# Fewer filler products, chunk 0's norm on VectorE, and experts on pairs of chunks

**Trace summary.** How to read it: one execution, slowest core, us unless ns; L and a number is a source line. 1 busy time by engine, 2 the same in 40 slices (tenths; PEclk the granted TensorE clock), 3 DMA queues, 4 the chain that set the end, 5 groups by cost and what they waited for, 6 DMA issues and landing times.

```text
span 169.6 us, 4275 instructions
## 1 busy us (share of the span) xinstructions
PE 162.7 (96%) x1353; PEld 160.0 (94%) x1353; DVE 131.2 (77%) x583; ACT 88.9 (52%) x249; POOL 50.6 (30%) x85
## 2 busy tenths in 40 slices
PE   7999999999999999999999999999999999999970
PEld 7999999899999999999999999999999999999960
DVE  2766759599998898798888987997679887876452
ACT  3232660394586557635864676478543854364510
POOL 6330623350452604416214053062013511301001
PEclk9999999999999999999999999999999999999996
DMA  3439910000000000000110001000000011000101
GB/s 84 103 85 323 259 34 4 0 0 0 4 4 0 6 0 0 6 0 0 31 37 2 0 0 35 0 0 23 14 2 0 4 33 31 4 0 0 31 4 31
DMA packets 8437, 5.06 MB, mean 30 GB/s; under 512 B 1624, under 2 KB 7904, under 8 KB 8416
## 3 DMA queue, kind: packets, MB, share of 16 engines
q1 hardware_dynamic: 8352, 4.79, 10.2%
q0 software_dynamic: 64, 0.00, 0.0%
HBM read 3.74 MB, written 1.05 MB: 28 GB/s over the span
## 4 chain that ended last, share of the span: by engine, by line
PE 61%; DVE 1%; POOLq 0%; issue 0%; DVEq 0%
PE D L596 28%; PE Z L582 7%; PE Z L583 7%; PE Z L584 7%; PE KR L452 4%; PE AT L452 3%; PE QK L452 2%; PE TV L452 1%; PE AT L449 1%; PE QK L449 1%; DVE res L898 1%; POOLq L37 0%; PE TV L449 0%; DVE stats L632 0%; DVE res L647 0%
## 5 line engine op out<-in xcount | busy, mean ns | idle before, releaser
L596 PE MATMUL D<-w_sb,hid 128*128 128x128 f32 x512 | 67.5, 276 | 0.0
L413 ACT ACTIVATE hid<-Z 128x256 f32<-128x256 f32 x128 | 46.3, 383 | 39.3 <-PE Z L584 39.0
L596 PEld LDWEIGHTS D<-w_sb,hid 128*128 128x128 f32 x512 | 62.1, 192 | 0.0
L898 DVE SCALAR_TENSOR_TENSOR res<-D,gates,res 128x128 f32<-128x128 f32 x128 | 38.8, 345 | 12.4 <-PE D L596 11.5
L582 PE MATMUL Z<-x_hi,w_hi 128*128 128x256 f32 x128 | 42.1, 329 | 0.0
L244 POOL TENSOR_TENSOR rstd<-var_eps,neg_half 128x2 f32<-128x2 f32 (+1 forms) x32 | 25.9, 809 | 39.8 <-DVE var_eps L642 38.9
L583 PE MATMUL Z<-x_lo,w_hi 128*128 128x256 f32 x128 | 36.0, 281 | 0.0
L584 PE MATMUL Z<-x_hi,w_lo 128*128 128x256 f32 x128 | 35.9, 281 | 0.0
L456 PE MATMUL D<-ones 128*128 128x128 f32 x188 | 25.4, 293 | 1.0 <-POOL ones L209 1.0
L456 PEld LDWEIGHTS D<-ones 128*128 128x128 f32 x188 | 24.3, 208 | 1.1 <-POOL ones L209 1.0
L582 PEld LDWEIGHTS Z<-x_hi,w_hi 128*128 128x128 f32 x128 | 24.3, 190 | 0.4 <-issue 0.2
(11 more groups left out here) (105 smaller groups left out, 218.5 us busy)
## 6 DMA issues: line engine op xcount, KB each, us to landing
x_rows<-in_L_attn_x SPq DMA_DIRECT2D x8, 128.0 KB, 4.8
w_sb<-in_L_ffn_w SPq DMA_DIRECT2D x1, 1024.0 KB, 7.3
out<-res SPq DMA_DIRECT2D x8, 128.0 KB, 1.8
att_w<-in_L_ffn_in_proj_w SPq DMA_DIRECT2D x1, 192.0 KB
mix_w<-in_L_attn_Wk SPq DMA_DIRECT2D x1, 64.0 KB, 2.2
mix_w<-in_L_attn_Wv SPq DMA_DIRECT2D x1, 64.0 KB, 2.4
mix_w<-in_L_attn_Wr SPq DMA_DIRECT2D x1, 64.0 KB, 2.3
mix_w<-in_L_attn_Wo SPq DMA_DIRECT2D x1, 64.0 KB, 2.3
```

Of the source, the lines that this page charges most:

```text
L413: nc.scalar.activation(hid[:, k % HG, t, 0:width], Z[t][:, 0:width], ACT.Gelu).then_inc(hid_set, 1)
L596: last = nc.tensor.matmul(D[k % 2][:, b * P:(b + 1) * P], hid[:, k % HG, t, b * P:(b + 1) * P], w2_sb[:, e, t, :], start=(t == 0), stop=(t ...
L898: last = dve.scalar_tensor_tensor(out=res[:, c, b, :], in0=D[k % 2][:, n * P:(n + 1) * P], scalar=gates[:, c, b, e:e + 1], in1=res[:, c, b ...
```

**Starting point.**

| what | before |
|---|---|
| median of 3 runs | 170.84 us (170.73 to 171.36) |
| profiled execution, its own time | 171.29 us |
| span of the profile | 169.6 us |
| PE busy | 162.7 us (96%) |
| DVE busy | 131.2 us (77%) |
| ACT busy | 88.9 us (52%) |
| POOL busy | 50.6 us (30%) |
| products of ones, L456 | x188, 25.4 us busy |
| DVE `add`, L898, 128x128 | x128, 38.8 us busy, 345 ns each |
| POOL `rstd`, L244 | 728 ns for 128x2, 1054 ns for 128x4 |
| last piece of PE work in the chain that ended last | starts 162.31 us, lasts 1.80 us |
| granted PE clock | 1.00 in every stretch read up to 160 us |

**Reference program.**

```python
# x: (2, 1024, 128). Block 1, a gated linear recurrence over time:
xn = layernorm(x, gamma, beta)
k, v, r = xn @ Wk.T, xn @ Wv.T, xn @ Wr.T
kv = k * v
csum = cumsum(kv * sigmoid(time_decay) ** t, axis=1)
wkv = sigmoid(time_first) * kv + sigmoid(time_decay) * shift_by_one(csum)
x = layernorm(x + (sigmoid(r) * wkv) @ Wo.T)
# Block 2, attention over a first axis of length 2, then 8 experts, the 2 best kept:
hn = layernorm(x, ln1_w, ln1_b)
q, key, v = split(hn @ in_w.T + in_b, 3)
x1 = x + causal_attention(q, key, v, heads=16) @ out_w.T + out_b
hn2 = layernorm(x1, ln2_w, ln2_b)
gates = keep_top2(softmax(hn2 @ router_w.T))
hmid = gelu(einsum('th,ehf->tef', hn2, w1))            # F = 256
y = einsum('tef,efh->th', hmid * gates[:, :, None], w2)
return layernorm(x + x1 + y)
```

**Modification.** There are five parts.

- Filler: the calls of `keep_busy` and `begin_busy` come to 39 products in place of 94, each as wide as before (128 columns).
- Chunk 0: `wkv_in`, the two rsqrt of the second norm and `hn` are rearranged. VectorE makes `wkv_in` and `hn`; GpSimd takes the two rsqrt one by one.
- `make_kr` is cut into `make_k` and `make_r`. `make_kq` and `make_vo` become `make_qo`, which needs only `hnT`, and `make_kv`, which needs the difference `hd`. Query and key products now lie in different banks (QK and AT).
- The experts' steps are 16 on one chunk (chunks 0 and 1) and 24 on two chunks of 512 tokens. The first `up` of a unit begins with the products that need only the high part.
- All lists of calls are written anew, and the third norm's statistics are taken for each batch row.

```diff
-    UNITS = tuple((c, c + 1) for c in range(NC))
+    UNITS = ((0, 1), (1, 2), (2, 4), (4, 6), (6, 8))
...
-            def make_kq(c):
+            def make_qo(c):
+                if c == 0:
+                    pe.wait_ge(att_wT_set, 1)
+                    pe.wait_ge(value_out_set, 1)
+                pe.wait_ge(hnT_set, c + 1)
+                wait(pe, logits_set, c)
+                project(QK[:, 0:TB], att_wT[:, 0, :], hnT[:, c % R, 2, :]).then_inc(q_made, 1)
+                project(AT[:, P:2 * P], hnT[:, c % R, 0, :], value_out_wT[:, :]).then_inc(o_made, 1)
+
+            def make_kv(c):
                 if c == 0:
                     pe.wait_ge(att_wT_set, 1)
                 pe.wait_ge(hd_set, c + 1)
...
+                project(AT[:, 0:P], att_wT[:, 1, :], hnT[:, c % R, 1, :])
+                project(AT[:, 2 * P:3 * P], att_wT[:, 2, :], hnT[:, c % R, 1, :]).then_inc(kdvd_made, 1)
...
+                if e == 0:
+                    pe.wait_ge(x_hi_set, end)
+                    for t in range(FT):
+                        wait(pe, hid_set, FT * (k - 1) + t + 1)
+                        f = slice(t * P, (t + 1) * P)
+                        nc.tensor.matmul(Z[t][:, 0:width], w1_hi[:, e, f], hi, start=True, stop=False)
+                        nc.tensor.matmul(Z[t][:, 0:width], w1_lo[:, e, f], hi, start=False, stop=False)
+                    pe.wait_ge(x_lo_set, end)
+                    for t in range(FT):
+                        f = slice(t * P, (t + 1) * P)
+                        nc.tensor.matmul(Z[t][:, 0:width], w1_hi[:, e, f], lo, start=False, stop=True).then_inc(z_made, 1)
+                    return
...
-            begin_busy(14); turn_mix_weights(); turn_xn(0); keep_busy(7); make_kr(0); make_v(0); turn_att_weights()
-            turn_rout_weights(); keep_busy(4); fold_value_out(); keep_busy(6); fold_att_bias(); keep_busy(6)
-            make_mix(0); turn_xn(1); keep_busy(4); make_kr(1); make_v(1); keep_busy(11); turn_hn(0); keep_busy(11)
-            make_kq(0); make_vo(0); keep_busy(2); make_mix(1); make_score(0); keep_busy(5); make_att(0)
-            keep_busy(23); turn_xn(2); keep_busy(1); turn_hn2(0); make_kr(2); make_logits(0); make_v(2); up(0)
...
+            begin_busy(7); turn_mix_weights(); turn_xn(0); keep_busy(3); make_k(0); make_v(0); turn_rout_weights()
+            turn_att_weights(); make_r(0); fold_value_out(); keep_busy(4); fold_att_bias(); make_mix(0)
+            keep_busy(12); turn_hn(0); keep_busy(5); make_qo(0); turn_xn(1); make_kv(0); keep_busy(1); make_score(0)
+            make_v(1); make_k(1); keep_busy(1); make_att(0); make_r(1); turn_xn(2); keep_busy(2); make_v(2)
+            keep_busy(3); make_mix(1); turn_hn2(0); keep_busy(1); make_k(2); make_logits(0); make_r(2); up(0)
+            turn_hn(1); up(1); make_qo(1); make_kv(1); down(0); up(2); make_score(1); make_mix(2); down(1); up(3)
+            make_att(1); turn_xn(3); up(4); make_k(3); make_v(3); up(5); turn_hn2(1); make_r(3); down(2)
...
+            def wkv_in_first():
+                dve.wait_ge(tab_step, TAB_STEPS)
+                dve.wait_ge(kv_set, 1)
+                dve.tensor_tensor(wkv_in[:, 0], kv[:, 0],
+                                  decay_tab[:, 0:TB].rearrange("p (o t) -> p o t", o=1).to_broadcast([P, B, TB]),
+                                  ALU.mult).then_inc(wkv_in0_set, 1)
...
+            def hn_first():
+                normalize(hn[:, 0], u_rows[:, 0], 0, 1, hn_first_set)
```

More of the change, by code:

```diff
@@ L155, in build @@
         z_made, hid_set, down_done, y_set = sem("z_made"), sem("hid_set"), sem("down_done"), sem("y_set")
-        neg_mean_set = sem("neg_mean_set")
+        neg_mean_set, rstd1_both, hn_first_set, wkv_in0_set = (
+            sem(n) for n in ("neg_mean_set", "rstd1_both", "hn_first_set", "wkv_in0_set"))
+        k_made, r_made, q_made, o_made, kdvd_made = (sem(n) for n in ("k_made", "r_made", "q_made", "o_made", "kdvd_made"))
+        ln2_stats = [sem(f"ln2_stats{b}") for b in range(B)]
+        ln2_moments = [sem(f"ln2_moments{b}") for b in range(B)]
         out_set, stored = sem("out_set"), sem("stored")
@@ L252, in rstd1, with rstd1_first, rstd1_second @@
                 wait(pool, xp_set, c + 1 - R)
-                wait(pool, hn_set, c + 1 - R)
+                if c == R:
+                    pool.wait_ge(hn_first_set, 1)
+                wait(pool, hn_set, c - R)
                 to_rstd(c, 1, 2)
+            def rstd1_first():
+                to_rstd(0, 1)
+            def rstd1_second():
+                pool.wait_ge(ln_var[1], 1)
+                pool.tensor_tensor(rstd[:, 1, 0, 1], var_eps[:, 1, 0, 1], neg_half[:, 1], ALU.pow).then_inc(rstd1_both, 1)
             def rstd2(c):
@@ L298, in _ @@
             constants(); identity(); load_decay(); head_blocks_below(); head_blocks_above(); rstd0(0); sigmoid_exp()
[L299 to L307, removed]
+            negate_mean(0); rstd1_first(); rstd1_second(); shifts(0); rstd0(1); xb_rows(0); rstd0(2); wkv_ins(1)
+            res_rows(0); rstd2(0); negate_mean(1); rstd1(1); shifts(1); wkv_ins(2); xb_rows(1); rstd0(3)
+            res_rows(1); rstd2(1); negate_mean(2); rstd1(2); wkv_ins(3); shifts(2); xb_rows(2); negate_mean(3)
+            rstd1(3); shifts(3); res_rows(2); rstd2(2); xb_rows(3); rstd0(4); res_rows(3); rstd2(3); rstd0(5)
+            wkv_ins(4); rstd0(6); negate_mean(4); rstd1(4); shifts(4); wkv_ins(5); xb_rows(4); rstd0(7)
+            negate_mean(5); rstd1(5); shifts(5); res_rows(4); xb_rows(5); rstd2(4); wkv_ins(6); negate_mean(6)
+            rstd1(6); shifts(6); rstd3(0); res_rows(5); rstd2(5); xb_rows(6); wkv_ins(7); negate_mean(7); rstd1(7)
+            shifts(7); xb_rows(7); res_rows(6); rstd2(6); rstd3(1); rstd3(2); rstd3(3); res_rows(7); rstd2(7)
+            rstd3(4); rstd3(5); rstd3(6); rstd3(7)
         @block.scalar
@@ L355, in hn_rows @@
             def hn_rows(c):
+                assert c > 0
                 act.wait_ge(shift_set, c + 1)
@@ L444, in _ @@
-            gelu(63, 1)
+            mix_weights(); xnT_cols(0); k_copy(0); rout_weights(); att_weights(); r_gate(0); value_out_weights()
+            high_w1(0); xp_rows(0); hnT_cols(0); high_w1(1); high_w1(2); q_copy(0); xnT_cols(1); high_w1(3)
+            score_tanh(0); k_copy(1); r_gate(1); xnT_cols(2); hn2T_cols(0); high_x(0); k_copy(2); logits_copy(0)
+            r_gate(2); route_tanh(0); hn_rows(1); gelu(0, 0); gelu(0, 1); hnT_cols(1); xp_rows(1); gelu(1, 0)
+            gelu(1, 1); q_copy(1); gelu(2, 0); gelu(2, 1); score_tanh(1); gelu(3, 0); gelu(3, 1); xnT_cols(3)
@@ new lines, in _ @@
+            gelu(4, 0); gelu(4, 1); k_copy(3); gelu(5, 0); hn2T_cols(1); high_x(1); hn_rows(2); gelu(5, 1)
+            logits_copy(1); r_gate(3); hnT_cols(2); xp_rows(2); gelu(6, 0); gelu(6, 1); q_copy(2); gelu(7, 0)
+            gelu(7, 1); score_tanh(2); route_tanh(1); gelu(8, 0); gelu(8, 1); hn_rows(3); xp_rows(3); gelu(9, 0)
+            hnT_cols(3); gelu(9, 1); hn2T_cols(2); high_x(2); gelu(10, 0); logits_copy(2); gelu(10, 1); q_copy(3)
+            gelu(11, 0); gelu(11, 1); score_tanh(3); gelu(12, 0); gelu(12, 1); gelu(13, 0); gelu(13, 1); xnT_cols(4)
@@ new lines, in _ @@
+            gelu(14, 0); gelu(14, 1); k_copy(4); hn2T_cols(3); high_x(3); gelu(15, 0); gelu(15, 1); r_gate(4)
+            xnT_cols(5); logits_copy(3); gelu(16, 0); gelu(16, 1); gelu(17, 0); gelu(17, 1); k_copy(5); hn_rows(4)
+            xp_rows(4); hnT_cols(4); r_gate(5); route_tanh(2); gelu(18, 0); gelu(18, 1); q_copy(4); xnT_cols(6)
+            gelu(19, 0); score_tanh(4); gelu(19, 1); k_copy(6); hn_rows(5); xp_rows(5); gelu(20, 0); gelu(20, 1)
+            hnT_cols(5); r_gate(6); hn2T_cols(4); high_x(4); gelu(21, 0); logits_copy(4); gelu(21, 1); xnT_cols(7)
@@ new lines, in _ @@
+            q_copy(5); gelu(22, 0); score_tanh(5); gelu(22, 1); hn_rows(6); gelu(23, 0); gelu(23, 1); k_copy(7)
+            xp_rows(6); hnT_cols(6); hn2T_cols(5); high_x(5); r_gate(7); logits_copy(5); gelu(24, 0); gelu(24, 1)
+            q_copy(6); route_tanh(3); gelu(25, 0); gelu(25, 1); score_tanh(6); hn_rows(7); xp_rows(7); gelu(26, 0)
+            gelu(26, 1); gelu(27, 0); gelu(27, 1); hnT_cols(7); hn2T_cols(6); high_x(6); gelu(28, 0); gelu(28, 1)
+            logits_copy(6); q_copy(7); gelu(29, 0); score_tanh(7); gelu(29, 1); gelu(30, 0); gelu(30, 1)
@@ L519, in turn_hn @@
             def turn_hn(c):
-                pe.wait_ge(hn_set, c + 1)
-                wait(pe, s_tanh_set, c)
+                if c == 0:
+                    pe.wait_ge(hn_first_set, 1)
+                else:
+                    pe.wait_ge(hn_set, c)
+                wait(pe, x1_set, c)
                 for b in range(B):
@@ L568, in up @@
                 first, end, width = tokens(k)
-                if e == 0:
-                    pe.wait_ge(x_lo_set, end)
                 if k < E:
@@ L577, in up @@
                 lo = x_lo[:, first:end, :].rearrange("p c n -> p (c n)")
+                if e == 0:
```

(86 more changed lines are left out.)

167 lines of the change are left out of this document (40 added, 127 removed).

**Outcome.** Run time went down by 0.65%.

The changed kernel took 169.56 us (median of 20 runs, 169.1 to 171.84) against 170.81 us (20 runs, 170.22 to 171.52) before. The ratio is 0.9935, 95% interval 0.9917 to 0.9952. It is a little faster, by 1.25 us in medians.

The account below looks back on a forecast made before the run. The prediction took TensorE to bound the kernel from the first expert step, and chunk 0's chain before it. It summed 170.84 - 6.0 - 3.0 + 1.8 + 4.5 = 168.1 us and predicted 168.0 us, range 163.0 to 172.5 us.

Parts of the forecast that it names:

- direction: Whole kernel: forecast faster, with a chance of 0.67, against 0.11 for within 0.5% and 0.22 for slower.
- The start: Before the first `up`: less filler and `hn` near 16 us put it at 28.3 us, 6.0 us saved.
- The width: Expert steps on two chunks: 24 wide steps save 0.13 us each over two narrow ones, 3.0 us.
- The stall before the first pair of chunks: First `up` to chunks 2 and 3: VectorE's 39 us against TensorE's 34.5 us stalls TensorE about 4.5 us.
- The tail: After the last unit: two chunks to normalize and store, four adds in place of two, 1.8 us more.
- The clock: Near the start: with less filler the granted clock may dip; nothing in the sum, room in the range.

**Why the prediction was right in direction and too large.**

- The outcome. The change gained 1.25 us in medians and 2.0 us between the profiled spans; 168.0 us was forecast, 2.8 us under the kernel before, and 169.56 us was measured. The main cause of the gain is the filler (products of ones) that stood in front of ready work and is gone. In the kernel before with only 25 of its 94 products of ones taken out, all behind chunk 0's scan, the time was 166.75 us (0.9752 of before, interval 0.9724 to 0.978). The rest of the change lost most of that again. Against that run the changed kernel has 0.34 us less to the first `up` (29.30 against 29.64 us), 1.57 us more from there to the end of the last `down` (131.37 against 129.80), and 1.47 us more behind it (6.93 against 5.46). The sum is 2.7 us, the difference of the two spans (167.6 and 164.9).
- The start: forecast 6.0 us saved, measured 4.98. That filler went from in front of ready work was right. The products of ones after the attention (5.30 us) and those ahead of three earlier steps went, and the first `up` moved from 34.28 to 29.30 us. What was missed is what comes behind the second norm. Its `hn` was put at about 16 us and started at 16.58, as TensorE's list holds the bias product ahead of the mix product and waited 2.42 us for a transfer, until 13.21 us, with the mixed tile ready at 11.33 us. But this wait does not set the first `up`. In an execution with the same lists up to there (only the last pair of chunks was cut in two) `hn` started at 15.99 us, as forecast, and the first `up` came at 29.33 us. With the mix product moved ahead of the bias product it came at 29.45 us, and at 29.92 us with the weight casts moved as well. After 20 us VectorE's list, 9.15 of 10 us busy, has chunk 1's scan and mix ahead of chunk 0's third norm. With the third norm put ahead of them its `hn` started 1.01 us earlier and the first `up` came at 28.74 us, 0.56 us earlier; the granted clock fell to 0.53 right behind it, and the kernel took 173.16 us. What sets the rest of the 1.0 us stays open.
- The width: forecast 3.0 us saved, 0.13 us for each step on two chunks, measured nothing. This is the step that failed. The 0.20 us between the first two products of a step against 0.11 us between the others was read as a cost per step. By these rows it would be 0.09 us a step and 2.2 us for 24 of them, not 3.0; and it is no such cost. The start of a first product is recorded while the `down` before it still runs (in the kernel before 161.36 us, with the `down` of 160.55 us ending at 161.60), and the `down` is the shorter for it: from its start to that product are 0.81 us, where eight more of its products take 0.90 us (1.95 us for 16, 1.05 us for 8). Two wide `down`s start 3.18 us apart, and two narrow steps took 3.18 us. With the last eight wide steps made sixteen narrow ones the last `down` ended at 160.83 us against 160.67. TensorE's time went by columns: 0.23 us between products of 512 columns and 0.116 us between those of 256. The Trainium skill, "TensorE: Matmul & The Clock Gate", section "Wait — 56ns, not 53.3ns?", gives the distance between bf16 products at 2.4 GHz as their columns over the clock and a fixed 2.5 ns. From that an estimate is 0.216 us for 512 columns and 0.109 us for 256; the trace, with products in fp32r, shows about 7% more in both.
- The stall before the first pair of chunks: forecast 4.5 us, as VectorE's list up to there was summed to 39 us against 34.5 us of TensorE's. Measured are 1.56 us more from the first `up` to the end of the last `down`. This term was mis-sized, and its place was wrong in part. TensorE is idle for 1.48 of 38 us up to the first wide `up` and for nothing in the 93 us after it, against 0.10 of 33 us before. VectorE was busy for 33.30 of those 38 us, so it was not full, and the loss is single waits. They do not lie at the pair: 1.13 us of them fall in 30 to 40 us, and TensorE is full from 60 us to the pair's first step at 67.36 us. The largest one recorded is 0.87 us, for chunk 1's `hn` on ScalarE. Chunk 1's mix product started 2.8 us ahead of the first `up` (26.50 and 29.30 us); in the kernel before with 25 products of ones fewer it started 7.7 us ahead (21.97 and 29.64 us), and there TensorE was idle for 0.11 of the 129.80 us behind the first `up`. That chunk 1's later place in the new lists causes the waits is read from this comparison; no run moved it alone.
- The tail: forecast 1.8 us, measured 1.42. With the last pair as two units the tail fell from 6.93 to 5.47 us and the kernel took 168.35 us (0.9861 of before).
- The clock: nothing was put in the sum, and the changed kernel's profile shows 1.00 up to 160 us. Its 20 executions had mean clocks of 0.979 or more but for one, 171.84 us at 0.97. The same number of products of ones in the old order does not keep it: in the profiled execution the granted clock was 0.69 from 10 to 20 us, and three of four times were 168.6 to 169.7 us, at mean clocks of 0.960 to 0.969. The fourth was 166.7 us at 0.992.
- The sum. In the traces it is -4.98 + 0 + 1.56 + 1.42 = -2.0 us, where -6.0 - 3.0 + 4.5 + 1.8 = -2.7 us was forecast. Two terms were far off, 3.0 and 2.9 us, with opposite signs, and hid each other, which is luck; what shows is the start's miss of 1.0 us less 0.4 us of the tail. The other 0.7 us to the medians' 1.25 us is that the profiled executions lie 0.5 us above and 0.2 us below their medians. The execution of before lost its part early: its first transposes started at 6.53 us, and at 6.09 us in the kernel with 25 products of ones fewer, which has the same list up to there.

**What to carry to other kernels.**

Filler in front of a bound engine costs most of its length wherever the work behind it is ready. Here 25 products, an estimated 5.6 us by the 5.14 us from the first of 46 of their instructions (26.45 us) to the next work (31.59 us), held the first expert step back by 4.64 us (up to 0.4 us of that is the slower start of the one profiled execution of before). Cut it where the trace shows the inputs done, and leave it where the engine would stand idle: in these runs that kept the clock, and a cut everywhere did not. Try such a small cut alone before rebuilding the order: here it gave 4.1 us, and the whole change, with new lists and pairs of chunks, ended 2.8 us behind it. A wider step on an engine that is full by columns saved nothing, and a last unit of twice the size pays at the end for all that must follow it. The distance between two starts is a cost only if what stands ahead of it is not the shorter for it; take the distance over a whole step.

**What the runs showed of the hardware.**

- The same start gives two speeds. In two kernels TensorE ran 14 filler instructions from 1.05 us to 4.4 us, idled 0.63 us and then made the same four transposes, which took 0.63 us in the changed kernel and 1.09 us with the bias product moved. Their timelines:

```profile
5.04 0.63 PE L457 MATMUL Z<-ident,mix_w 128*128 128x128 f32 x4 [0.63 <-DMA mix_w<-in_L_attn_Wo]
```

```profile
5.03 1.09 PE L457 MATMUL Z<-ident,mix_w 128*128 128x128 f32 x4 [0.62 <-DMA mix_w<-in_L_attn_Wo]
```

  The granted clock reads 1.00 for 0 to 10 us in both, so the first microseconds have to be read from the products' own durations. The Trainium skill, "TensorE: Matmul & The Clock Gate", section "What's actually happening", says that the point at which the clock rises varies from run to run, by 0.5 us either way. These rows agree that it varies, and show more than that: the value projection (two instructions) still took 1.06 us at 8.47 us with the bias product moved, and 0.59 us at 7.40 us in the changed kernel.
- Taking filler out can halve TensorE's speed for microseconds: 1.22 us for four mix products that took 0.61 us, at a granted clock of 0.69 over 10 to 20 us, with 0.97 us of waiting for a transfer just ahead and less filler ahead of it than in the kernel before. At 168.96 us the kernel was still faster than with all the filler (171.0 us).
